# Rows and u stored by block, dt turned back once and doubled by a DMA, sums in 64x64 tiles, and two of three GpSimd products merged, in a four-direction state-space scan with an expert layer

## The chip, the core and the metric

One core of a Trainium2 chip runs the whole program. The metric is device time in microseconds (us). The engines are TensorE (PE in the rows; PEld is its weight load), VectorE (DVE), ScalarE (ACT), GpSimd (POOL) and SyncE (SP), which only issues the DMAs. They run beside each other and wait for one another by semaphores.

## The reference, cut to what matters

Four images of 32x32 pixels (1024 tokens) with 384 channels go through two layers; the change touches the first. Of it the part that matters here is a scan over the tokens in K=4 directions, with 192 inner channels and 16 states for each channel:

```python
x_hwwh = jnp.stack([x_flat, x_t], 1)                 # the tokens in row order and in column order
xs = jnp.concatenate([x_hwwh, jnp.flip(x_hwwh, -1)], 1)
x_dbl = jnp.einsum('bkdl,kcd->bkcl', xs, x_proj_w)
dts, Bs, Cs = jnp.split(x_dbl, [R, R + N], axis=2)   # R = 24, N = 16
dts = jax.nn.softplus(jnp.einsum('bkrl,kdr->bkdl', dts, dt_projs_w) + dt_projs_b)
# for every token t of a direction:
#   h = h * exp(d_t * A) + (d_t * u_t) * B_t          h: 192 channels x 16 states
#   y_t = sum over the 16 states of h * C_t  (+ D * u_t)
y = out_y[:, 0] + inv_y[:, 0] + wh_y + invwh_y       # the four directions added in one order
```

Ahead of it stand a group norm, a projection and a 3x3 convolution with silu; behind it a layer norm, a gate, a projection, and then the second layer (group norm, router over 4 experts, two products with a gelu between).

## The kernel before, in words

The program has three parts, each ended by all engines: `head`, `scan` and `tail`.

`head` works on two pairs of images. VectorE runs the convolution (nine taps for each of three channel groups, called kinds), ScalarE makes `xc` of it with silu, and GpSimd writes a second copy `xct` in column order (L513). SyncE stores both to DRAM as `u`. TensorE makes the rows dt, B and C of all directions from them (`x_proj`), ScalarE copies them to `dbl`, which has two buffers (`take_xd`, L399), and SyncE stores them as `xd`.

`scan` has 16 units: image b, orientation o, direction s. In a unit, channels lie in three groups of 64, and the 16 states in eight pairs; the partitions of a tile hold 64 channels times 2 states, and the columns are the 1024 tokens. So a unit has 24 steps (pair n, group g), and step s goes through five engines:

- ScalarE, `decay`: a = exp(dup * A), two steps ahead, where `dup` is dt with its 64 channels on both halves of the partitions.
- TensorE, `spread_b` (L693): the input term goes to `pb` in PSUM, two buffers, in 32 products with 64x64 tiles of the array. It waits until the scan of two steps before is done.
- VectorE, `step_h` (L884): `tensor_tensor_scan` over the tokens writes `h` (nine buffers, three pairs).
- GpSimd, `times_c` (L917): h times the row of C, which SyncE has loaded to all partitions (`crow`, three buffers).
- TensorE, `add_y` (L709, L713): the halves of the partitions are added and summed over the states in PSUM (`py`, `py2`), with the 128x64 matrix `mask` as weights, in two products of 512 columns. It runs LAG = 7 steps behind the spread.

What one unit needs of the next is made in between, in chunks with a fixed slot (the step in which TensorE does them, behind the spread and the sum): "Z" (dt before softplus, tokens on the partitions, slots 0 to 3), "BT" (B turned, slot 4), "UT" (u turned, slots 5 to 8, every second unit), and "DUP" (dt turned back and doubled, six chunks in slots 17 to 22). All chunks share one PSUM tile `pm`, which ScalarE empties (L751). Token t lies in block t mod 8, so `tokens` reads every eighth column. Softplus lies on VectorE in steps 9 to 14 (L851 to L860), and `times_u` (L866), which multiplies dt by u for the next unit, in step 15. GpSimd also makes half of the block-diagonal matrices `dd` of B in four-state pieces (`build_d`, L591), behind its steps 4 and 13; ScalarE makes the other half row by row (L776).

Every engine works in the order of its program. SyncE's queue in `scan` runs over the pairs n: it loads the row of C for pair n when GpSimd is done with pair n-3, and in between the rows and u of later units.

## Time and profile before

| | us |
|---|---|
| median of 2 runs (1805.83 to 1827.79) | 1816.81 |
| the profiled execution, its own time | 1818.39 |
| its span, first to last instruction | 1816.5 |
| TensorE busy in the span | 1542.4 (85%) |
| VectorE busy | 1283.5 (71%) |
| GpSimd busy | 1087.0 (60%) |
| ScalarE busy | 977.0 (54%) |

The span has the head up to 159 us, the preparation of the first unit up to 222 us, the 16 units up to some 1453 us, and the tail. Times are of one execution; a group of rows below says which view it comes from. "Granted clock" is the share of TensorE's full speed (2.4 GHz) that it was given in a stretch; it is either 1 or 0.5 at any moment.

### The profile page before, as it was taken

The numbers are of one execution on the slowest core, as the hardware profiler recorded it, in microseconds if no ns is written. First come the engines' busy times: TensorE is split into PE (matmuls) and PEld (weight loads), VectorE is DVE, ScalarE is ACT, GpSimd is POOL, SyncE is SP. The second block draws the span as 40 slices with busy tenths as digits, with TensorE's granted clock in tenths as the row PEclk, the third lists the DMA queues.
The fourth block names the chain that finished last, engine by engine and source line by source line (L and its number), as shares of the span: only waits on it lengthen the run. The fifth ranks groups of instructions, "written<-read, shape, count | busy, mean of one in ns | idle before, by whom it ended". The sixth has DMA issues, their size and how long they took to land. (4 is left out here: it accounts for less than half of the span.)

```text
span 1816.5 us, 68355 instructions
## 1 busy us (share of the span) xinstructions
PE 1542.4 (85%) x31560; PEld 972.2 (54%) x31560; DVE 1283.5 (71%) x1082; ACT 977.0 (54%) x1892; POOL 1087.0 (60%) x462
## 2 busy tenths in 40 slices
PE   7897489797987979789697888969798949989998
PEld 6653356464554646556465555646455524545565
DVE  4880387978788788887869878887888995442311
ACT  2323576675766667676676757667676421121212
POOL 0111088887888888888878877888888950020000
PEclk8897589999999999999999989999999967876989
DMA  8225013222222222212222222222222350010201
GB/s 322 95 98 205 1 50 82 78 81 71 61 60 65 76 82 79 79 52 65 67 74 79 78 72 59 65 67 81 71 78 62 129 225 2 1 70 1 70 26 44
DMA packets 47598, 141.76 MB, mean 78 GB/s; under 512 B 7991, under 2 KB 16695, under 8 KB 46801
## 3 DMA queue, kind: packets, MB, share of 16 engines
q1 hardware_dynamic: 47312, 137.39, 24.5%
q8 instruction: 248, 4.06, 1.0%
q14 instruction: 38, 0.30, 0.1%
HBM read 104.86 MB, written 32.51 MB: 76 GB/s over the span
## 5 line engine op out<-in xcount | busy, mean ns | idle before, releaser
L917 POOL TENSOR_TENSOR s_h<-s_h,s_crow 128x1024 f32<-128x1024 f32 x384 | 926.6, 2431 | 249.4 <-DVE s_h L884 247.5
L884 DVE TENSOR_TENSOR_SCAN s_h<-s_a,s_pb 128x1024 f32<-128x1024 f32 x384 | 868.5, 2278 | 228.3 <-PE s_pb L693 198.2
L693 PE MATMUL s_pb<-k_area,s_dtut 64*64 64x64 f32 x24576 | 482.9, 226 | 160.3 <-DVE s_h L884 139.2
L693 PEld LDWEIGHTS s_pb<-k_area,s_dtut 64*64 64x64 f32 x24576 | 427.5, 139 | 341.7 <-DVE s_h L884 200.6
L792 ACT ACTIVATE s_a<-s_dup,s_aneg 128x1024 f32<-128x1024 f32 x384 | 437.2, 1139 | 68.7 <-DVE s_h L884 68.7
L709 PE MATMUL s_py<-s_h,k_mask 128*64 128x512 f32 x1024 | 285.5, 634 | 26.3 <-ACT y_y L798 13.7
L776 ACT ACTIVATE k_area<-k_mask,s_bt 128x64 f32<-128x64 f32 x1024 | 281.6, 337 | 0.0
L675 PEld LDWEIGHTS s_pm<-k_eye,y_y 64*64 64x64 f32 x3072 | 103.9, 142 | 97.0 <-issue 92.6
L713 PE MATMUL s_py<-s_h,k_mask 128*64 128x512 f32 x512 | 148.1, 652 | 0.4 <-POOL s_h L917 0.4
L751 ACT COPY s_dup<-s_pm 128x512 f32<-128x512 f32 x96 | 56.2, 586 | 157.4 <-PE s_pm L675 157.4
L591 POOL TENSOR_TENSOR k_area<-s_bt,k_mask 128x2048 f32<-128x2048 f32 x32 | 115.9, 3623 | 33.3 <-ACT s_bt L751 33.3
L675 PE MATMUL s_pm<-k_eye,y_y 64*64 64x64 f32 x3072 | 117.5, 229 | 16.0 <-DVE y_y L860 11.8
L655 PEld LDWEIGHTS s_pm<-k_wdt,k_rows 25*128 25x128 f32 x256 | 66.6, 325 | 56.0 <-issue 50.6
L655 PE MATMUL s_pm<-k_wdt,k_rows 25*128 25x192 f32 x256 | 84.3, 452 | 7.7 <-PEq L119 4.3
L513 POOL COPY h_xct<-h_xc 128x1024 f32<-128x1024 f32 x6 | 13.8, 2329 | 122.4 <-ACT h_xc L393 122.4
L1256 POOL TENSOR_TENSOR t_gated<-t_yt,t_sz 128x256 f32<-128x256 f32 x16 | 13.2, 824 | 118.5 <-DVE t_yt L1302 118.5
L1220 ACT COPY t_out<-t_small 128x384 f32<-128x384 f32 x32 | 15.2, 478 | 123.9 <-PE t_small L1162 123.9
L1134 PE MATMUL t_big<-t_xn,k_w 128*128 128x512 f32 x144 | 80.2, 718 | 0.0
L768 ACT ACTIVATE s_pm<-y_y 128x512 f32<-128x512 f32 x48 | 28.6, 596 | 93.6 <-DVE y_y L860 93.5
L709 PEld LDWEIGHTS s_py<-s_h,k_mask 128*64 128x64 f32 x1024 | 52.8, 138 | 48.2 <-ACT y_y L798 14.1
L751 ACT COPY y_y<-s_pm 128x384 f32<-128x384 f32 x64 | 30.6, 478 | 77.1 <-PE s_pm L655 77.1
L1159 PE MATMUL t_small<-k_w,k_area 128*128 128x384 f32 x192 | 68.3, 492 | 0.0
(156 smaller groups left out, 1413.6 us busy)
## 6 DMA issues: line engine op xcount, KB each, us to landing
s_crow<-scratch_xd SPq DMA_DIRECT2D x256, 256.0 KB, 4.0
k_area<-in_x_dram SPq DMA_DIRECT2D x4, 1536.0 KB, 7.5
scratch_xt<-h_xt SPq DMA_DIRECT2D x4, 1536.0 KB, 10.5
k_u<-scratch_u SPq DMA_DIRECT2D x12, 512.0 KB, 4.8
y_y<-scratch_y SPq DMA_DIRECT2D x4, 1536.0 KB, 10.4
k_area<-scratch_xt SPq DMA_DIRECT2D x4, 1536.0 KB, 8.4
out_dram<-t_out SPq DMA_DIRECT2D x32, 192.0 KB, 1.9
scratch_xd<-h_dbl SPq DMA_DIRECT2D x8, 512.0 KB, 2.6
```

What stands on the lines that cost most here:

```text
L591: tt(dd[:, rows_n].rearrange("p n k j -> p (n k) j"), bt[:, u % 2, rows_n].rearrange("p n k -> p (n k)").unsqueeze(2).broadcast_to(shape), ...
L655: mm = pe.matmul(pm[:, x * DI:(x + 1) * DI], tokens(rows[0:R + 1], 2 * i + x), wdt[:, o + 2 * s], start=True, stop=True)
L675: mm = pe.matmul(pm[par * HALF:(par + 1) * HALF, blk::BLK], dt_of[here, blk, g * HALF:(g + 1) * HALF], eye[here, here], start=True, stop=True)
L693: mm = pe.matmul(pb[par * HALF:(par + 1) * HALF, step % 2, r * BANK + blk:(r + 1) * BANK:BLK], dtut[here, u % 2, blk, g * HALF:(g + 1) * H ...
L709: mm = pe.matmul(py[g * HALF:(g + 1) * HALF, q], mask[:], h[:, at + g, q], start=first, stop=last)
L713: mm = pe.matmul(py2[lh * HALF:(lh + 1) * HALF], mask[:], h[:, at + 2, q], start=first, stop=last)
L751: nc.scalar.copy(dst, src).then_inc(chunk_taken, 1)
L776: row = nc.scalar.activation(dd[:, n, blk], mask[:], ACT.Identity, scale=bt[:, u % 2, n, blk:blk + 1])
L792: nc.scalar.activation(a[:, step % RING], dup[:, u % 2, g], ACT.Exp, scale=aneg[:, col:col + 1]).then_inc(a_ready, 1)
L884: nc.vector.tensor_tensor_scan(h[:, step % (TRIPLES * CG), f], a[:, step % RING, f], pb[:, step % 2, f], 0.0, ALU.mult, ALU.add).then_inc( ...
L917: nc.gpsimd.tensor_tensor(h[:, at], h[:, at], crow[:, n % CROWS], ALU.mult).then_inc(hc_ready, 1)
L1134: mm = pe.matmul(big_of("F1", b, j)[:, q], w1[:, c, j * P:(j + 1) * P], xn[:, b % 2, c, q], start=(c == 0), stop=(c == NC - 1))
```

## The change

- In the head, the columns of the stored rows `xd` and of a new DRAM tensor `ub` are in block order, so that `tokens` reads 128 neighbouring columns. ScalarE writes `dbl` in two copies in place of one (dt and B by block, C as it was). GpSimd makes six more copies for each pair of images (`xb`, two buffers), and SyncE stores them as `ub` ahead of the rows; `u` itself is stored in row order only.
- "DUP" has four chunks, slots 16 to 19: eight transpositions each, of 64 tokens by 128 channels (the first two) or by 64 (the last two). ScalarE copies each 64 channels once, and a DMA from SBUF to SBUF writes them to the other half of the partitions; `decay` waits for it. SyncE issues it between two rows of C, and waits there for ScalarE's copies.
- `add_y` uses 64x64 tiles with the identity as weights: four products of 512 columns, the two halves of the partitions going to different banks of PSUM. A part waits for the part before it.
- `times_c` takes groups 0 and 1 of a pair in one instruction of 2048 columns, and group 2 in one of 1024. `build_d` follows pairs 1 and 4.
- `step_h` waits, for the first group of a pair already, until all three parts of the sums of three pairs before are done (before: two parts for groups 0 and 1).

The core of the diff (left out: the layout of `wx`, names of semaphores, waits at the end of the head):

```diff
-    return order + [("DUP", i) for i in range(2 * CG)]
+    return order + [("DUP", i) for i in range(4)]
...
-    return {"Z": 0, "BT": 4, "UT": 5, "DUP": 17}[what] + i
+    return {"Z": 0, "BT": 4, "UT": 5, "DUP": 16}[what] + i
...
+                for kind in range(KIND):
+                    sp.wait_ge(xc_ready, pair * KIND + kind + 1)
+                    sp.dma_start(d["u"][pair, kind], xc[:, kind]).then_inc(u_out, 16)
+                for o in range(2):
                     for kind in range(KIND):
-                        sp.wait_ge(ready, pair * KIND + kind + 1)
-                        sp.dma_start(d["u"][pair, o, kind], t[:, kind]).then_inc(u_out, 16)
+                        i = (pair * 2 + o) * KIND + kind
+                        sp.wait_ge(xb_ready, i + 1)
+                        sp.dma_start(d["ub"][pair, o, kind], xb[:, i % 2]).then_inc(ub_out[i % 2], 16)
...
+                need(act, xb_ready, 2 * KIND * pair)
...
-                nc.scalar.copy(dbl[:, i % 2], big[use_p(pair, k) % 2][:]).then_inc(xd_taken, 1)
+                src = big[use_p(pair, k) % 2]
+                nc.scalar.copy(dbl[0:3 * PR, i % 2].rearrange("p (k j) -> p k j", k=BLK), by_block(src[0:3 * PR]))
+                nc.scalar.copy(dbl[3 * PR:P, i % 2], src[3 * PR:P, :]).then_inc(xd_taken, 1)
...
+                for o, t in enumerate((xc, xct)):
+                    for kind in range(KIND):
+                        i = (pair * 2 + o) * KIND + kind
+                        pool.wait_ge(xct_ready, KIND * (pair + 1))
+                        need(pool, ub_out[i % 2], 16 * (i // 2))
+                        nc.gpsimd.tensor_copy(xb[:, i % 2].rearrange("p (k j) -> p k j", k=BLK), by_block(t[:, kind]))\
+                          .then_inc(xb_ready, 1)
...
-            return t[:, blk::BLK]
+            return t[:, blk * P:(blk + 1) * P]
...
-                need(sp, hc_ready, CG * (n - CROWS + 1))
+                need(sp, hc_ready, 2 * (n - CROWS + 1))
...
+            def double(u, groups):
+
+                for g in groups:
+                    sp.wait_ge(chunk_taken, CHUNK[u, "DUP", 1 if g < 2 else 3] + 1)
+                    have = slice(HALF, P) if g == 1 else slice(0, HALF)
+                    lack = slice(0, HALF) if g == 1 else slice(HALF, P)
+                    sp.dma_start(dup[lack, u % 2, g], dup[have, u % 2, g]).then_inc(dup_in[g], 16)
...
+                    if n == 7 and u + 1 < UNITS:
+                        double(u + 1, range(CG))
...
-                    for x in range(2):
-                        blk = 2 * i + x
-                        pe.transpose(pm[:, x * DI:x * DI + P], tokens(u01[:], blk), eye[:])
-                        for lh in range(2):
-                            part = slice(lh * HALF, (lh + 1) * HALF)
-                            mm = pe.matmul(pm[part, x * DI + P:(x + 1) * DI], tokens(u2[part], blk), eye[part, part],
-                                           start=True, stop=True)
+                    for lh in range(2):
+                        part = slice(lh * HALF, (lh + 1) * HALF)
+                        for x in range(2):
+                            blk = 2 * i + x
+                            pe.matmul(pm[part, x * DI + P:(x + 1) * DI], u2[part, blk * HALF:(blk + 1) * HALF], eye[part, part],
+                                      start=True, stop=True)
+                        mm = pe.transpose(pm[:, lh * DI:lh * DI + P], tokens(u01[:], 2 * i + lh), eye[:])
...
-                    g, r = i // 2, i % 2
+                    r, chans = i % 2, slice(0, P) if i < 2 else slice(P, DI)
                     here = slice(r * HALF, (r + 1) * HALF)
                     for blk in range(BLK):
-                        for par in range(2):
-                            mm = pe.matmul(pm[par * HALF:(par + 1) * HALF, blk::BLK], dt_of[here, blk, g * HALF:(g + 1) * HALF],
-                                           eye[here, here], start=True, stop=True)
+                        mm = pe.transpose(pm[0:chans.stop - chans.start, blk::BLK], dt_of[here, blk, chans], eye[here, here])
...
-                if part < 2:
-                    pe.wait_ge(hc_ready, CG * n + 2)
-                    q = halves()[part]
-                    for g in range(2):
-                        mm = pe.matmul(py[g * HALF:(g + 1) * HALF, q], mask[:], h[:, at + g, q], start=first, stop=last)
-                else:
-                    pe.wait_ge(hc_ready, CG * n + 3)
-                    for lh, q in enumerate(halves()):
-                        mm = pe.matmul(py2[lh * HALF:(lh + 1) * HALF], mask[:], h[:, at + 2, q], start=first, stop=last)
+                pe.wait_ge(hc_ready, 2 * n + (1 if part == 0 else 2))
+                need(pe, y_added, CG * n + part)
+                for r in range(2):
+                    here = slice(r * HALF, (r + 1) * HALF)
+                    into = (part + r) % CG
+                    opens, closes = first and part == (0, 0, 1)[into], last and part == (2, 1, 2)[into]
+                    for x in range(2):
+                        if into < 2:
+                            dst, src = py[x * HALF:(x + 1) * HALF, halves()[into]], h[here, at + x, halves()[into]]
+                        else:
+                            dst, src = py2[x * HALF:(x + 1) * HALF], h[here, at + 2, halves()[x]]
+                        mm = pe.matmul(dst, eye[here, here], src, start=opens, stop=closes)
...
-                    dst, src = dup[:, u % 2, g, r * BANK:(r + 1) * BANK], pm[:]
+                    cols = halves()[i % 2]
+                    if i < 2:
+                        nc.scalar.copy(dup[HALF:P, u % 2, 1, cols], pm[HALF:P])
+                    dst, src = dup[0:HALF, u % 2, 0 if i < 2 else 2, cols], pm[0:HALF]
...
-                    act.wait_ge(chunk_taken, CHUNK[u, "DUP", 2 * g + 1] + 1)
+                    act.wait_ge(dup_in[g], 16 * (u + 1))
...
-                need(dve, y_added, CG * (n - TRIPLES) + (2 if g < 2 else 3))
+                need(dve, y_added, CG * (n - TRIPLES + 1))
...
-            def times_c(step):
-                n = step // CG
-                at = step % (TRIPLES * CG)
-                if step % CG == 0:
-                    pool.wait_ge(crow_in[n % CROWS], 32 * (n // CROWS + 1))
-                pool.wait_ge(h_ready, step + 1)
-                nc.gpsimd.tensor_tensor(h[:, at], h[:, at], crow[:, n % CROWS], ALU.mult).then_inc(hc_ready, 1)
+            def times_c(n, groups):
+                at, c = n % TRIPLES * CG, crow[:, n % CROWS]
+                pool.wait_ge(crow_in[n % CROWS], 32 * (n // CROWS + 1))
+                pool.wait_ge(h_ready, CG * n + groups.stop)
+                here = h[:, at + groups.start:at + groups.stop]
+                nc.gpsimd.tensor_tensor(here, here, c.unsqueeze(1).broadcast_to([P, groups.stop - groups.start, L]),
+                                        ALU.mult).then_inc(hc_ready, 1)
...
-                    if i == 4:
+                for n in range(NP):
+                    times_c(u * NP + n, range(0, 2))
+                    times_c(u * NP + n, range(2, CG))
+                    if n == 1:
                         build_d(pool, nc.gpsimd.tensor_tensor, u, 3, d_pool)
-                    if i == 13 and u + 1 < UNITS:
+                    if n == 4 and u + 1 < UNITS:
                         build_d(pool, nc.gpsimd.tensor_tensor, u + 1, 1, d_pool)
```

## Rows read from the trace of the kernel before

**Rows 1.** The scan among the costliest groups: busy us, mean ns | idle before, releaser.
```profile
L884 DVE TENSOR_TENSOR_SCAN s_h<-s_a,s_pb 128x1024 f32<-128x1024 f32 x384 | 868.5, 2278 | 228.3 <-PE s_pb L693 198.2
```
**Rows 2.** Two units in windows: PE, PEld, DVE, ACT, POOL busy, clock, DMA share, GB/s.
```profile
454.20:531.20 77.00, 67.56 (x1890) 43.81 (x1889) 64.52 (x38) 53.06 (x109) 65.22 (x26) 1.00 0.23 60
531.20:613.20 82.00, 66.90 (x1850) 41.83 (x1850) 64.39 (x39) 53.83 (x108) 65.06 (x26) 0.94 0.27 76
```
**Rows 3.** Timeline of VectorE in the clean unit: start, us, work, count, idle before.
```profile
...
470.42 2.29 DVE L884 TENSOR_TENSOR_SCAN s_h<-s_a,s_pb 128x1024 f32<-128x1024 f32 x1 [0.79 <-PE s_pb L693]
...
483.76 2.29 DVE L884 TENSOR_TENSOR_SCAN s_h<-s_a,s_pb 128x1024 f32<-128x1024 f32 x1 [1.04 <-PE s_pb L693]
...
504.82 2.28 DVE L884 TENSOR_TENSOR_SCAN s_h<-s_a,s_pb 128x1024 f32<-128x1024 f32 x1
509.97 6.63 DVE L884 TENSOR_TENSOR_SCAN s_h<-s_a,s_pb 128x1024 f32<-128x1024 f32 x3
```
**Rows 4.** Timeline of TensorE, a step with a Z chunk.
```profile
302.32 1.16 PE L693 MATMUL s_pb<-k_area,s_dtut 64*64 64x64 f32 x64
303.42 1.08 PE L709 MATMUL s_py<-s_h,k_mask 128*64 128x512 f32 x4
304.42 1.27 PE L655 MATMUL s_pm<-k_wdt,k_rows 25*128 25x192 f32 x4
305.62 1.10 PE L693 MATMUL s_pb<-k_area,s_dtut 64*64 64x64 f32 x59
```
**Rows 5.** TensorE elsewhere: two projections of the head, and B turned.
```profile
93.78 5.74 PE L302 MATMUL h_big<-h_xn,h_win 128*128 128x512 f32 x13
...
114.09 8.07 PE L317 MATMUL h_pz<-h_win,h_xn 128*128 128x192 f32 x48
...
168.30 1.06 PE L659 MATMUL s_pm<-k_eye,k_rows 16*128 16x16 f32 x8 [0.57 <-ACT y_y L751]
```
**Rows 6.** Timelines of VectorE and GpSimd around one times_u.
```profile
261.73 2.28 DVE L884 TENSOR_TENSOR_SCAN s_h<-s_a,s_pb 128x1024 f32<-128x1024 f32 x1
...
270.94 3.03 DVE L866 TENSOR_TENSOR s_dtut<-y_y,s_ut 128x1536 f32<-128x1536 f32 x1
...
264.09 2.38 POOL L917 TENSOR_TENSOR s_h<-s_h,s_crow 128x1024 f32<-128x1024 f32 x1 [1.08 <-DVE s_h L884]
266.42 3.63 POOL L591 TENSOR_TENSOR k_area<-s_bt,k_mask 128x2048 f32<-128x2048 f32 x1
270.00 15.62 POOL L917 TENSOR_TENSOR s_h<-s_h,s_crow 128x1024 f32<-128x1024 f32 x6
```
**Rows 7.** Durations by line: ns min/median/max, first and last start.
```profile
L866 DVE TENSOR_TENSOR s_dtut<-y_y,s_ut x16: 1757/3031/3037, 193.6 to 1375.1; 128x1536 f32<-128x1536 f32 x16
...
L1256 POOL TENSOR_TENSOR t_gated<-t_yt,t_sz x16: 719/836/919, 1479.9 to 1610.0; 128x256 f32<-128x256 f32 x16
...
L1257 POOL TENSOR_TENSOR t_gated<-t_yt,t_sz x16: 451/565/762, 1480.6 to 1610.7; 128x128 f32<-128x128 f32 x16
```
**Rows 8.** Timelines of the head: GpSimd's copies, VectorE's taps, ScalarE's silu.
```profile
101.67 3.07 POOL L513 COPY h_xct<-h_xc 128x1024 f32<-128x1024 f32 x1 [18.86 <-ACT h_xc L393]
132.55 1.98 POOL L513 COPY h_xct<-h_xc 128x1024 f32<-128x1024 f32 x1 [27.81 <-ACT h_xc L393]
...
96.34 11.96 DVE L444 SCALAR_TENSOR_TENSOR h_acc<-h_xpad,h_conv_p,h_acc 128x1024 f32<-128x1024 f32 x8
...
120.23 10.53 DVE L444 SCALAR_TENSOR_TENSOR h_acc<-h_xpad,h_conv_p,h_acc 128x1024 f32<-128x1024 f32 x8
...
134.91 2.18 ACT L393 ACTIVATE h_xc<-h_acc,h_conv_p 128x1024 f32<-128x1024 f32 x2
```
**Rows 9.** ScalarE before the first unit: DUP copies, rows of dd; then the DMA of C's rows.
```profile
198.34 0.58 ACT L751 COPY s_dup<-s_pm 128x512 f32<-128x512 f32 x1 [2.07 <-PE s_pm L675]
...
209.46 11.55 ACT L776 ACTIVATE k_area<-k_mask,s_bt 128x64 f32<-128x64 f32 x48
...
s_crow<-scratch_xd SPq DMA_DIRECT2D x256, 256.0 KB, 4.0
```

More of the change, by code:

```diff
@@ L100, in load_rows, with load_u @@
     rows = keep["rows"]
-    sp.dma_start(rows[0:R], d["xd"][b, o, 2 * PR + s * PR:2 * PR + s * PR + R]).then_inc(shared["rows_in"], 16)
-    sp.dma_start(rows[PR:PR + N], d["xd"][b, o, s * PR:s * PR + N]).then_inc(shared["rows_in"], 16)
-def load_u(sp, d, keep, shared, b, o):
+    sp.dma_start(rows[0:R], d["xd"][b, o, s * PR:s * PR + R]).then_inc(shared["rows_in"], 16)
+    sp.dma_start(rows[PR:PR + N], d["xd"][b, o, 2 * PR + s * N:2 * PR + (s + 1) * N]).then_inc(shared["rows_in"], 16)
+def load_u(sp, d, keep, shared, b, what):
     part = slice(b % 2 * HALF, (b % 2 + 1) * HALF)
-    sp.dma_start(keep["u01"][:], d["u"][b // 2, o, b % 2]).then_inc(shared["u_in"], 16)
-    for lh, q in enumerate(halves()):
-        sp.dma_start(keep["u2"][lh * HALF:(lh + 1) * HALF], d["u"][b // 2, o, 2, part, q]).then_inc(shared["u_in"], 16)
+    src = d["u"][b // 2] if what == "skip" else d["ub"][b // 2, ("flat", "turned").index(what)]
+    sp.dma_start(keep["u01"][:], src[b % 2]).then_inc(shared["u_in"], 16)
+    for lh in range(2):
+        dst, rest = keep["u2"][lh * HALF:(lh + 1) * HALF], src[2, part]
+        if what == "skip":
+            sp.dma_start(dst, rest[:, halves()[lh]]).then_inc(shared["u_in"], 16)
+        else:
+            sp.dma_start(dst.rearrange("c (k j) -> c k j", k=BLK),
+                         rest.rearrange("c (k r j) -> c k r j", k=BLK, r=2)[:, :, lh]).then_inc(shared["u_in"], 16)
 def head(nc, d, keep, keep_from, shared):
@@ L137, in head @@
         xct = sb("xct", [P, KIND, L])
+        xb = sb("xb", [P, 2, L])
         zt = sb("zt", [P, TT, 2 * DI])
@@ L172, in head @@
         u_out = sem("u_out")
+        xb_ready = sem("xb_ready")
+        ub_out = [sem(f"ub_out{i}") for i in range(2)]
         xd_done = sem("xd_done")
@@ L235, in _ @@
                     load_rows(sp, d, keep, shared, 0)
-                    load_u(sp, d, keep, shared, 0, 0)
+                    for i in range(2):
+                        sp.wait_ge(ub_out[i], 16 * KIND)
+                    load_u(sp, d, keep, shared, 0, "flat")
                 store_z(pair)
-                for o, (t, ready) in enumerate(((xc, xc_ready), (xct, xct_ready))):
+                for kind in range(KIND):
+                    sp.wait_ge(xc_ready, pair * KIND + kind + 1)
+                    sp.dma_start(d["u"][pair, kind], xc[:, kind]).then_inc(u_out, 16)
+                for o in range(2):
                     for kind in range(KIND):
-                        sp.wait_ge(ready, pair * KIND + kind + 1)
-                        sp.dma_start(d["u"][pair, o, kind], t[:, kind]).then_inc(u_out, 16)
+                        i = (pair * 2 + o) * KIND + kind
+                        sp.wait_ge(xb_ready, i + 1)
+                        sp.dma_start(d["ub"][pair, o, kind], xb[:, i % 2]).then_inc(ub_out[i % 2], 16)
                 for k in range(PROJ):
@@ L249, in _ @@
             sp.wait_ge(u_out, U_STORED * PAIRS)
+            for i in range(2):
+                sp.wait_ge(ub_out[i], 16 * KIND * PAIRS)
             for i in range(2):
@@ L390, in silu_conv @@
                 need(act, u_out, U_STORED * pair)
-                need(act, xct_ready, KIND * pair)
+                need(act, xb_ready, 2 * KIND * pair)
                 need(act, xd_done, PROJ * pair)
@@ L510, in _ @@
                     pool.wait_ge(xc_ready, pair * KIND + kind + 1)
-                    need(pool, u_out, U_STORED * pair)
                     need(pool, xd_done, PROJ * pair)
@@ L549, in scan @@
         crow_in = [sem(f"crow_in{i}") for i in range(CROWS)]
+        dup_in = [sem(f"dup_in{g}") for g in range(CG)]
         chunk_done = sem("chunk_done")
@@ L1500, in lay_out @@
         w = xw[2 * r:2 * r + 2]
-        wx[:, 0, :, r * PR:(r + 1) * PR] = w[:, 0:P, R:]
-        wx[:, 0, :, (2 + r) * PR:(2 + r) * PR + R] = w[:, 0:P, 0:R]
-        for rows in (slice(0, HALF), slice(HALF, P)):
-            wx[:, 1, rows, r * PR:(r + 1) * PR] = w[:, P:, R:]
-            wx[:, 1, rows, (2 + r) * PR:(2 + r) * PR + R] = w[:, P:, 0:R]
+        for at, part in ((r * PR, slice(0, R)), (2 * PR + r * N, slice(R, R + N)), (3 * PR + r * N, slice(R + N, R + 2 * N))):
+            cols = slice(at, at + part.stop - part.start)
+            wx[:, 0, :, cols] = w[:, 0:P, part]
+            wx[:, 1, 0:HALF, cols] = wx[:, 1, HALF:P, cols] = w[:, P:, part]
     o["wx"] = np.ascontiguousarray(wx.reshape(4, P, P).transpose(1, 0, 2))
```

24 lines of the change are left out of this document (13 added, 11 removed).

## The prediction

> **What bounds the kernel now.** I read first the costliest groups, then one unit in windows, then VectorE's and TensorE's timelines of that unit. The groups show that the scan on VectorE was kept waiting for TensorE's spread for 198.2 us in all [rows 1]. The windows show why the shares of busy time say little: in a clean unit of 77.0 us TensorE is busy 67.6, GpSimd 65.2 and VectorE 64.5 [rows 2]; none is full, so they must take turns at being the limit. VectorE's timeline cuts the unit, which begins at 454.2, into stages [rows 3]: steps 0 to 4 (Z and BT chunks) end at 470.42, 3.24 us a step, each scan waiting for TensorE; steps 5 to 8 (UT) end at 483.76, 3.34 a step, again TensorE; steps 9 to 14 (softplus) end at 504.82, 3.51 a step with VectorE back to back; step 15, with times_u, takes 5.15; steps 16 to 23 (DUP) take the 21.2 us to the end of the unit. Three scans in a row take 6.63, so a scan costs 2.2 when nothing is late. VectorE alone would need 24 x 2.2, 7.9 for softplus and 2.95 for times_u, some 63.7 of the 77.0. The rest, 13 us, is TensorE's, in the steps that hold chunks.
>
> **TensorE per step.** In a step with a Z chunk the starts lie 1.10 (spread to sum), 1.00 (sum to Z) and 1.20 (Z to spread) apart, 3.30 in all, which is the scan's step [rows 4]. A sum is two rounds of 512 columns. Thirteen matmuls of 512 columns on the whole array follow one another at (5.74 - 0.6)/12 = 0.43 us [rows 5], so two rounds are worth 0.86 and 0.14 goes elsewhere, as the tile shape changes to 128x64 and back. The spread gives up something on its side too: its records end 0.06 after the sum has begun. With the same 64x64 tiles on both I take 1.00 for the spread and 0.88 for the sum, 1.88 for a plain step instead of 2.10. The bounds are 1.80 and 2.10 (no gain). The Z chunk reads its weights from neighbouring columns instead of every eighth: the head does four matmuls of 192 columns with such weights in 4 x 8.07/48 = 0.67 [rows 5], and two changes of shape are left, so I take 1.0 (0.8 to 1.2). BT: eight transpositions with 128 columns of weights take 1.06 [rows 5]; I take 0.95. UT keeps its number of shape changes and puts a half's two products behind each other: 3.34 - 2.10 = 1.25, unchanged (1.0 to 1.4). DUP drops from six chunks of 16 products to four of eight transpositions; the first two are like BT's, 1.0, and the last two have half the columns, 0.5 (bounds 0.5 and 1.2 for each).
>
> **By stage.** Steps 0 to 4: 5 x 1.88 + 4 x 1.0 + 0.95 = 14.35, less the 0.9 by which TensorE, no longer late in steps 20 to 23, is ahead when the unit begins: 13.5 for 16.2, a gain of 2.7 (0 to 3.5). Steps 5 to 8 with UT: 4 x 3.13 = 12.5, but the scan of step 9 now waits for the sum of its own slot, 1.0 more: 13.5 for 13.3. Units without UT have VectorE's or ScalarE's taking of y there; no change. Steps 9 to 14: VectorE's, no change. Steps 16 to 23: TensorE needs 8 x 1.88 + 2 x 1.0 + 2 x 0.5 = 18.0, of which the first spread, sum and DUP lie under step 15, so VectorE decides, 8 x 2.2 = 17.6 and 0.3 for the new wait: 17.9 for 21.2, a gain of 3.3 (1 to 3.6).
>
> The **new wait of step_h**: the first scan of a pair needs the sums of slot 3n. In a plain step spread, sum and the sum's end of 0.2 come to 2.1, under VectorE's 2.2: nothing. Behind a chunk the scan comes about 1 us later; TensorE is the limit there and makes it up within the pair, so it is in the stage sums. Behind this wait stand softplus and times_u; they lie in steps with slack. A part of the sums waits for the part before it, which ended one step earlier: nothing.
>
> **The doubling by DMA.** SyncE waits for the last DUP copy (slot 19, taken about step 20), and a load of this size from DRAM lands in 4.0 us [rows 9], two steps: step 22. The exponential for step 24 is issued in step 22. That is cover, of less than a step; without it each us late is a us per unit. Queued behind SyncE's wait are the next unit's first rows of C, which GpSimd needs behind scan 25: four steps. ScalarE's copies keep their number of six and their columns.
>
> **GpSimd and step 15.** times_u takes 1.757 at its fastest, in the preparation, and 3.03 in the units [rows 7], where it starts in the middle of a product of GpSimd that runs from 270.00 to 272.4 [rows 6]: it waits for that instruction's end. So what GpSimd does at that moment sets step 15. times_u starts 6.93 behind the end of scan 13 (264.01), and VectorE's part of that doesn't change [rows 6]. Now GpSimd starts the merged product of groups 0 and 1 there, 0.08 to 0.14 after the scan, then group 2 (start to start 2.33), then build_d with 3.63. Products of 128 and 256 columns take at least 0.451 and 0.719 [rows 7], 2.09 ns a column; so 2048 columns take 2.38 + 1024 x 0.00209 = 4.52, at most 2 x 2.38 = 4.76, and 0.05 less from start to start. build_d would start 6.88 to 7.18 behind the scan, nearly all of it behind times_u's 6.93. I take it that times_u comes first and waits only for the last of group 2: 1.85 instead of 3.03, step 15 gains 1.2. A gain for GpSimd's own time (65.2 a unit, then some 63) is worth nothing, as it waits for scans.
>
> The Trainium skill, GPSIMD Engine Reference, section Elementwise, gives 4.50 us for 2048 columns; by that build_d would start at 6.92, a hair ahead. SBUF — State Buffer, section Who interferes with whom, says that VectorE with two inputs in SBUF and a GpSimd read exclude each other, and that whoever issued first keeps the port for its whole instruction; the 3.03 agrees. By these two the result is the first rival.
>
> **Head and ends.** One of GpSimd's copies took 3.07 beside VectorE's taps and 1.98 alone, and the eight taps beside it 11.96 instead of 10.53: 1.43 lost per copy [rows 8]. The first pair's six new copies fall on the second pair's taps, in a row, and two later xct copies with them: eight times 1.4 to 1.9, about 14, so the taps end at 145 instead of 130.8. The last silu ended at 137.1 [rows 8] and now ends near 146: 9 us. Behind the second pair's last xct come six copies of 2 us, two at a time waiting for their stores, and SyncE stores the rows only after them; the projections that they lie beside took most of that time before. I take 8. Head: +17 (5 to 25). Preparing the first unit: six DUP rounds of 2.65 [rows 9] become four of about 2.5, -6; the doubling lies under ScalarE's 11.55 [rows 9]. At the end the last merged product starts later: +4.
>
> **The sum.** A unit with UT gains 2.7 - 0.2 + 1.2 + 3.3 = 7.0; I take 6.5, as VectorE can't pass from stage to stage without loss. The sixteenth unit prepares nothing, so 15 x 6.5 = 97. From the profiled execution's own time, which is 1.6 over the median: 1818.4 - 97 + 17 - 6 + 4 = 1736. Half-clock stretches as in the second window (0.94, 82.0 us) [rows 2] are taken as they are; TensorE will have more idle time, so up to 1 us a unit may be added.
>
> **Rivals.** (1) build_d starts just ahead of times_u. Then times_u waits for 3.6 of it and takes 5.2; step 15 takes 7.3, 3.4 more than forecast; 15 x 3.4 = 51, and some 8 for TensorE's lower clock after a longer idle stretch: 1795. For it: tens of nanoseconds decide. Against it: only the low end of the rows' range gets there. (2) Slower: the four tiles of a sum don't run side by side, and a sum takes two times 0.88, 1.75. A plain step is 2.75 on TensorE; steps 0 to 8 take 9 x 2.75 + 4.95 + 2.5 = 32.2, steps 9 to 15 stay at 25.0, steps 16 to 23 take 25.0: 82.2 for 77.0, 15 x 5.2 = 78, and 15 for head and ends: 1911. It decides from about 1.3 us a sum. Against it: the spreads run four tiles at once with the same partition halves, 64 products in 1.16 [rows 4]. The Trainium skill, TensorEngine Tiling (Array Packing), section Restrictions and Gotchas, says that different row tiles can't access one PSUM bank at the same time; the change sends the halves to different banks, so by it 1736 stands. (3) The doubling lands a step or two late: 4 x 15 = 60 back, 1796.
>
> **How the numbers follow.** Forecast 1736, chance 0.52; rival 1, 0.30; rival 2, 0.07; rival 3, 0.06; tile shape worth nothing (2.10 a plain step, some 2.6 less gain a unit, 1775), 0.05. The range is 1700 to 1810: from a head that costs 5 and somewhat faster chunks, up to rival 1 with 15 of the clock on top; rival 2 is left out. Measurement tells 2% from nothing, so faster means under 1780: 0.52 nearly whole and the low part of the others, 0.58; slower 0.08; within, 0.34.
>
> **What would show it.** In the profile after: 1.9 from spread to spread in plain steps; sums of four 64x64 products right behind the spread; steps 0 to 4 in 13.5, 16 to 23 in 17.9 with no wait for TensorE; times_u near 1.85 (forecast) or 5.2 (rival 1); exponentials that never wait for the DMA; the first instruction of the scan near 176. I am wrong if sums last over 1.3, or if build_d starts first.

## The result, and the profile after

The changed kernel takes 1736.49 us (median of 11 runs, 1714.22 to 1758.53); the kernel before, beside it, 1820.02 (10 runs). The ratio is 0.952, 95% interval 0.947 to 0.956: faster, by 84 us. The forecast was 1736. The ratio takes the faster executions alone (7 of the 11 and 9 of the 10), and the profiled one of the changed kernel, 1746.40 with a span of 1744.3 for 1816.5, is among the slower.

A sum that comes out right can be made of terms that don't. This table sets the terms beside the two traces; the stages are read from the starts of the scans, as means over the first 15 units.

| us | before | after | gain | forecast gain |
|---|---|---|---|---|
| first instruction of the scan part | 159.3 | 182.1 | -22.8 | -17 |
| from there to the first scan | 62.9 | 56.5 | 6.4 | 6 |
| a unit, steps 0 to 4 | 16.2 | 13.7 | 2.5 | 2.7 |
| steps 5 to 8 | 13.02 | 13.26 | -0.2 | -0.2 |
| steps 9 to 14 | 21.05 | 21.06 | 0 | 0 |
| step 15 | 5.15 | 3.85 | 1.3 | 1.2 |
| steps 16 to 23 | 23.15 | 20.4 | 2.75 | 3.3 |
| a unit in all | 78.56 | 72.25 | 6.3 | 6.5 |
| last unit, first to last scan | 50.1 | 57.4 | -7.3 | 0 |
| last scan's start to the end | 365.9 | 364.6 | 1.3 | -4 |

The 15 units give 94.7 (15 x 6.31); with -22.8, 6.4, -7.3 and 1.3 these make the 72.2 of the spans, but for rounding; the forecast's terms make 82. The last row says nothing of the change: the same stretch is 347 to 378 us in the traces of other kernels that end alike.

The groups (busy us, mean ns | idle before, releasers), different shapes apart, are those of [rows 1, 7]:

```profile
L930 DVE TENSOR_TENSOR_SCAN s_h<-s_a,s_pb 128x1024 f32<-128x1024 f32 x384 | 864.0, 2277 | 157.4 <-PE s_py L757 84.2 <-PE s_pb L734 48.3 <-ACT s_a L838 22.1
L962 POOL TENSOR_TENSOR s_h<-s_h,s_crow 128x2048 f32<-128x2048 f32 x128 | 583.3, 4557 | 173.7 <-DVE s_h L930 173.7
L962 POOL TENSOR_TENSOR s_h<-s_h,s_crow 128x1024 f32<-128x1024 f32 x128 | 303.7, 2372 | 0.7 <-DVE s_h L930 0.7
L622 POOL TENSOR_TENSOR k_area<-s_bt,k_mask 128x2048 f32<-128x2048 f32 x32 | 139.4, 4357 | 31.4 <-ACT s_bt L797 31.4
L912 DVE TENSOR_TENSOR s_dtut<-y_y,s_ut 128x1536 f32<-128x1536 f32 x16 | 27.7, 1734 | 0.0
```

The scan's wait for the spread fell from 198.2 to 48.3, but a wait for the sums, 84.2, has come. times_u takes 1.73 in every unit. A merged product takes 4.56, where 4.52 was worked out.

Two units in windows, a clean one and a bad one, against [rows 2]:

```profile
895.10:965.00 69.90, 58.63 (x1825) 36.88 (x1825) 62.59 (x37) 53.65 (x109) 63.21 (x19) 1.00 0.32 87
1105.70:1183.50 77.80, 57.28 (x1785) 36.09 (x1785) 62.83 (x37) 53.84 (x107) 67.73 (x20) 0.96 0.34 93
```

VectorE's timeline of the clean unit, against [rows 3]:

```profile
895.05 4.46 DVE L930 TENSOR_TENSOR_SCAN s_h<-s_a,s_pb 128x1024 f32<-128x1024 f32 x2 [1.33 <-PE s_py L757]
899.71 2.29 DVE L930 TENSOR_TENSOR_SCAN s_h<-s_a,s_pb 128x1024 f32<-128x1024 f32 x1 [0.20 <-PE s_pb L734]
903.47 6.67 DVE L930 TENSOR_TENSOR_SCAN s_h<-s_a,s_pb 128x1024 f32<-128x1024 f32 x3 [1.47 <-PE s_py L757]
911.86 4.47 DVE L930 TENSOR_TENSOR_SCAN s_h<-s_a,s_pb 128x1024 f32<-128x1024 f32 x2 [1.73 <-PE s_py L757]
917.01 2.29 DVE L930 TENSOR_TENSOR_SCAN s_h<-s_a,s_pb 128x1024 f32<-128x1024 f32 x1 [0.68 <-PE s_pb L734]
921.02 2.29 DVE L930 TENSOR_TENSOR_SCAN s_h<-s_a,s_pb 128x1024 f32<-128x1024 f32 x1 [1.73 <-PE s_py L757]
...
942.08 2.28 DVE L930 TENSOR_TENSOR_SCAN s_h<-s_a,s_pb 128x1024 f32<-128x1024 f32 x1
944.28 1.73 DVE L912 TENSOR_TENSOR s_dtut<-y_y,s_ut 128x1536 f32<-128x1536 f32 x1
945.92 11.27 DVE L930 TENSOR_TENSOR_SCAN s_h<-s_a,s_pb 128x1024 f32<-128x1024 f32 x5
957.66 6.64 DVE L930 TENSOR_TENSOR_SCAN s_h<-s_a,s_pb 128x1024 f32<-128x1024 f32 x3 [0.46 <-PE s_py L757]
965.03 2.29 DVE L930 TENSOR_TENSOR_SCAN s_h<-s_a,s_pb 128x1024 f32<-128x1024 f32 x1 [0.73 <-PE s_py L757]
```

Scans now come in groups of three, one pair at a time: the first of a pair waits for the sums. Steps 0 to 8 take 921.02 - 895.05 = 26.0 (forecast 27.0), steps 16 to 23 take 965.03 - 945.92 = 19.1 (forecast 17.9).

TensorE's timeline in the same unit, from the second Z chunk to the first UT, against [rows 4]:

```profile
897.64 0.91 PE L698 MATMUL s_pm<-k_wdt,k_rows 25*128 25x192 f32 x4
898.48 1.16 PE L734 MATMUL s_pb<-k_area,s_dtut 64*64 64x64 f32 x64
899.47 1.04 PE L757 MATMUL s_py<-s_h,k_eye 64*64 64x512 f32 x8
900.44 0.91 PE L698 MATMUL s_pm<-k_wdt,k_rows 25*128 25x192 f32 x4
...
906.03 0.67 PE L702 MATMUL s_pm<-k_eye,k_rows 16*128 16x16 f32 x8
906.62 1.16 PE L734 MATMUL s_pb<-k_area,s_dtut 64*64 64x64 f32 x64
907.60 1.04 PE L757 MATMUL s_py<-s_h,k_eye 64*64 64x512 f32 x8
908.46 0.39 PE L709 MATMUL s_pm<-k_eye,k_u 64*64 64x64 f32 x4
```

Spread to sum 0.98, sum to the next work 0.86: a plain step is 1.84 (forecast 1.88). A step with a Z chunk is 2.80, so Z adds 0.96 (1.0); BT adds 0.59 (0.95). The four tiles of a sum do run side by side.

### The profile page after: what moved, and what is told of

It reads as the page before. It is cut to its first block and busy times, and to the rows that moved or that the text cites. A ratio compares the mean times of both kernels' runs of the same rounds, so it can differ in the third digit from the quotient of the medians.

```text
span 1744.3 us, 66737 instructions
## 1 busy us (share of the span) xinstructions
PE 1417.7 (81%) x30536; PEld 874.1 (50%) x30536; DVE 1268.3 (73%) x1082; ACT 983.2 (56%) x1900; POOL 1092.4 (63%) x346
## 5 line engine op out<-in xcount | busy, mean ns | idle before, releaser
L962 POOL TENSOR_TENSOR s_h<-s_h,s_crow 128x2048 f32<-128x2048 f32 (+1 forms) x256 | 878.6, 3465 | 174.3 <-DVE s_h L930 174.3
L930 DVE TENSOR_TENSOR_SCAN s_h<-s_a,s_pb 128x1024 f32<-128x1024 f32 x384 | 864.0, 2277 | 157.4 <-PE s_py L757 84.2
L757 PE MATMUL s_py<-s_h,k_eye 64*64 64x512 f32 x3072 | 426.5, 610 | 30.8 <-ACT y_y L844 15.6
L622 POOL TENSOR_TENSOR k_area<-s_bt,k_mask 128x2048 f32<-128x2048 f32 x32 | 139.4, 4357 | 31.4 <-ACT s_bt L797 31.4
L757 PEld LDWEIGHTS s_py<-s_h,k_eye 64*64 64x64 f32 x3072 | 90.9, 138 | 42.7 <-issue 16.5
L1267 ACT COPY t_out<-t_small 128x384 f32<-128x384 f32 x32 | 15.2, 479 | 123.9 <-PE t_small L1209 123.9
L536 POOL COPY h_xct<-h_xc 128x1024 f32<-128x1024 f32 x6 | 15.2, 2535 | 110.6 <-ACT h_xc L415 110.6
L468 DVE SCALAR_TENSOR_TENSOR h_acc<-h_xpad,h_conv_p,h_acc 128x1024 f32<-128x1024 f32 x48 | 75.8, 1578 | 1.7
L698 PEld LDWEIGHTS s_pm<-k_wdt,k_rows 25*128 25x128 f32 x256 | 45.2, 207 | 62.0 <-issue 56.4
L698 PE MATMUL s_pm<-k_wdt,k_rows 25*128 25x192 f32 x256 | 66.4, 384 | 8.9 <-PEq L130 5.4
L717 PEld LDWEIGHTS s_pm<-k_eye,y_y 64*64 64x64 f32 (+1 forms) x512 | 34.9, 127 | 64.5 <-issue 60.7
L1256 ACT ACTIVATE k_area<-t_big,k_b 128x1024 f32<-128x1024 f32 x12 | 13.4, 1114 | 78.8 <-PE t_big L1181 78.7
L717 PE MATMUL s_pm<-k_eye,y_y 64*64 64x64 f32 (+1 forms) x512 | 44.6, 230 | 15.0 <-DVE y_y L906 11.8
```

The costliest lines, as they stand in the source:

```text
L468: eng.scalar_tensor_tensor(out, view, w, out, ALU.mult, ALU.add).then_inc(convolved[kind], 1)
L622: tt(dd[:, rows_n].rearrange("p n k j -> p (n k) j"), bt[:, u % 2, rows_n].rearrange("p n k -> p (n k)").unsqueeze(2).broadcast_to(shape), ...
L698: mm = pe.matmul(pm[:, x * DI:(x + 1) * DI], tokens(rows[0:R + 1], 2 * i + x), wdt[:, o + 2 * s], start=True, stop=True)
L717: mm = pe.transpose(pm[0:chans.stop - chans.start, blk::BLK], dt_of[here, blk, chans], eye[here, here])
L757: mm = pe.matmul(dst, eye[here, here], src, start=opens, stop=closes)
L930: nc.vector.tensor_tensor_scan(h[:, step % (TRIPLES * CG), f], a[:, step % RING, f], pb[:, step % 2, f], 0.0, ALU.mult, ALU.add).then_inc( ...
```

## The experiments

Ratios are to the kernel before, with 95% intervals. "Gaps" are stretches over 0.95 us from the start of one matmul to that of the next, within one spread or one sum, up to the last scan: nothing is waited for inside these, so the engine should not stop there.

**Undoing one part at a time.** First the sums:

```diff
-for r in range(2): ...                       # four 64x64 products, weights eye
+if part < 2: for g in range(2): mm = pe.matmul(py[g...], mask[:], h[:, at + g, q], ...)
+else: for lh, q in enumerate(halves()): mm = pe.matmul(py2[lh...], mask[:], h[:, at + 2, q], ...)
```

> The changed kernel with the sums alone put back: two products of 512 columns in 128x64 tiles with the mask as weights, and the scan's earlier wait with them. Theory A (TensorE's step sets steps 0 to 8, and nearly sets steps 16 to 23): a plain step goes back from 1.84 to 2.10 us and each chunk pays a change of tile shape again; 9 steps at 0.3 to 0.5 and 8 steps at 0.3, some of it in VectorE's shadow, 4 us a unit: 60 us over the changed kernel, 1795, ratio 0.987. Theory B (the gain came from DUP and GpSimd, the sums only left the path): at most 1 us a unit, 1750, ratio 0.962.

1719.69 us, ratio 0.943 (0.935 to 0.951). Both theories missed: without this part of the change the kernel is not slower, and perhaps faster. In steps 0 to 4 it loses, as A said, but half as much (14.5 instead of 13.7), and steps 16 to 23 take 18.1 instead of 20.4. The end of a unit in its timeline of VectorE:

```profile
993.66 8.81 DVE L927 TENSOR_TENSOR_SCAN s_h<-s_a,s_pb 128x1024 f32<-128x1024 f32 x4
1002.65 8.82 DVE L927 TENSOR_TENSOR_SCAN s_h<-s_a,s_pb 128x1024 f32<-128x1024 f32 x4 [0.17 <-PE s_pb L734]
```

Eight scans nearly end to end, as forecast for the changed kernel. And the gaps are 2, of 2.3 us in all; the changed kernel has 25, of 38.2, the one before 9, of 14.1. In three more traces with the scan part of TensorE unchanged (act_copies and the two small_op runs below) they make 28.5 to 40.8 us.

Then GpSimd's products:

```diff
-times_c(n, range(0, 2)); times_c(n, range(2, CG))   # build_d behind pairs 1 and 4
+times_c(step)                                       # build_d behind steps 4 and 13
```

> The changed kernel with GpSimd's products alone put back: one per step, build_d behind steps 4 and 13. Theory A (GpSimd matters only by what it does when times_u starts): times_u meets a running product again and takes 3.0 instead of 1.73 us, step 15 takes 5.1 instead of 3.85, 15 x 1.25 = 19 us: 1755, ratio 0.964; steps 16 to 23 stay near 18.5. Theory B (GpSimd's lateness holds the sums, and through them the scans, in steps 16 to 23 and 0 to 8): its single products come earlier to TensorE, and the waits of the scan for the sums (84 us) shrink: 1735 or less, ratio 0.953 or less.

1784.68 us, ratio 0.981 (0.973 to 0.988): 48 us slower than the changed kernel, where A said 19. Step 15 is 5.16, as A said; that is 1.3 of the 3.9 us that a unit grows. What comes with it shows in TensorE's timeline behind a step 15:

```profile
982.94 1.46 PE L734 MATMUL s_pb<-k_area,s_dtut 64*64 64x64 f32 x64 [2.58 <-DVE s_h L930]
984.09 2.01 PE L757 MATMUL s_py<-s_h,k_eye 64*64 64x512 f32 x8
986.03 1.06 PE L717 MATMUL s_pm<-k_eye,y_y 64*64 64x64 f32 x8
```

TensorE has waited 2.58 us for a scan, and a sum takes 2.01 instead of 1.04. From 40 us behind the first scan to the first scan of the last unit, the granted clock is at 0.5 for 133 us in 25 stretches; in the changed kernel for 51 us in 9. By estimate, 82 us more at half the clock cost TensorE at most 41 us, 2.7 a unit, which is the size of the other 2.6. That they are the whole of it isn't shown, and a long step 15 alone doesn't bring them about: the kernel before, with 5.15, has 65 us in 15.

Then DUP:

```diff
-return order + [("DUP", i) for i in range(4)]         # slots 16 to 19, and double()
+return order + [("DUP", i) for i in range(2 * CG)]    # slots 17 to 22, no DMA
```

> The changed kernel with DUP alone put back: six chunks of 16 products in slots 17 to 22, no doubling by DMA. Theory A (TensorE's work decides): a DUP step takes 2.8 to 3.0 us again instead of 2.2 to 2.75, 0.6 x 6 = 3.6 us a unit, less what VectorE gains elsewhere: 1785, ratio 0.981. Theory B (the doubling's transfers hold up TensorE's instructions at the end of a unit, where the trace shows it idle between products of one spread while it waits for nothing): these gaps over 0.95 us sum to 38 us in the changed kernel and 14 in the one before; without the transfers they fall to 14 or less, and the time is 1755, ratio 0.964. If only the number of products per us matters for the gaps, they fall too, but only in slots 17 to 22.

1805.01 us, ratio 0.989 (0.985 to 0.993): 68 us slower than the changed kernel, more than A. Steps 16 to 23 take 23.6 instead of 20.4, and the first scan comes 7.5 later. B is refuted: without the doubling there are 23 gaps, of 33 us, and old_sums, which has it, has 2. DUP is the part of the change worth most.

Then the order in DRAM:

```diff
-return t[:, blk * P:(blk + 1) * P]      # and the copies xb, the stores ub
+return t[:, blk::BLK]
```

> The changed kernel with the order of the rows and of u alone put back: tokens in every eighth column, no copies by block in the head. Theory A: the head is 23 us shorter (first instruction of the scan at 159 instead of 182, and the half-clock stretch of the projections gone), and a Z chunk takes 1.20 instead of 0.95 us, 1 us a unit in steps 0 to 4: -23 + 15 = 1729, ratio 0.950. Theory B (VectorE sets steps 0 to 4 already): the Z chunks cost nothing, 1715, ratio 0.942. Theory C (the reads of every eighth column cost more than the trace of before showed): 2 us a unit or more, 1745, ratio 0.959.

1742.46 us, ratio 0.958 (0.953 to 0.962): no difference from the changed kernel that the intervals show. A's sizes hold, 24.0 us at the first scan and 1.25 in steps 0 to 4, 1.4 a unit in all, and they cancel.

**The wait of the scan for the sums.**

```diff
-LAG = 7
+LAG = 6
```

> The changed kernel with LAG 6 in place of 7: each sum one step earlier, so that the sums which the scan of a pair waits for lie one slot ahead of that scan and not in its own slot. Theory A (the new wait of the scan for the sums, 84 us in the trace, is lost time): most of the 84 us goes, and what is left is TensorE's own lateness; 2 us a unit, 30 us: 1706, ratio 0.938. Theory B (TensorE is late there anyway, the wait only changes its name from the sums to the spread): steps 0 to 8 keep their 26 us, the wait for the spread grows by what the wait for the sums loses: 1730 to 1740, ratio 0.951. Theory C (GpSimd's product isn't ready one step earlier, so TensorE waits for it in order and the spreads behind it come late): slower than the changed kernel, 1750 or more.

1736.43 us, ratio 0.949 (0.941 to 0.958): B, by the time. Waits of VectorE (us in all, times, longest):

```profile
DVE s_h L930 <- PE s_pb L734: 117.9, 140, 8.0
```

The wait for the sums is gone, and that for the spread has grown from 48.3 to 117.9, so 14.6 of the 132.5 were saved. Most of the 84.2 was a name for TensorE's lateness, but not all. In the changed kernel 24.7 of it is the wait of a unit's first scan, which ends steps 16 to 23; here that scan waits 4.4 (for the spread), and steps 16 to 23 take 18.7 instead of 20.4, although their gaps stay (16, of 22.7 us; in the changed kernel 15, of 24.2). Steps 0 to 8 give back half of this, 27.8 instead of 26.9.

**TensorE's own instructions.** What are the gaps? The longest of the changed kernel stands in the bad unit above:

```profile
1175.64 0.60 PE L757 MATMUL s_py<-s_h,k_eye 64*64 64x512 f32 x2
1178.92 0.93 PE L757 MATMUL s_py<-s_h,k_eye 64*64 64x512 f32 x2 [2.69 <-issue]
```

TensorE stops between two products of one sum, waiting for nothing that the profile shows. The page lists a DMA queue of its own for instructions (packets, MB, share):

```profile
q8 instruction: 241, 3.95, 1.0%
```

TensorE's records are 61,746, 256 for each of the 241 packets of 16 KB. Numbered in order, 24 of the 25 gaps begin behind an instruction whose number is 192 or 193 modulo 256, and 24 end 1.2 to 1.7 us after a packet landed (here 1177.43 and 1178.92). TensorE had run out of instructions. Two packets never start closer than 3.35 us in this scan, and 5% of the distances are under 3.6. A plain step is 72 matmuls and 72 weight loads; with eight of DUP and their loads it is 160 instructions in a step of VectorE's 2.2 us, so a packet lasts 256/160 x 2.2 = 3.5 us. With the sums of two products it is 152, 3.7 us. By this estimate the second has room over the closest distances, and the first hardly any.

Two kernels move the count. The first takes the kernel with the old sums and issues four products of each spread twice:

```diff
-for blk in range(BLK):
+for blk in [0] + list(range(BLK)):
```

> The kernel old_sums with four of the 32 products of each spread issued twice (the same values to the same place, so that the result is the same): 72 matmul records a step, as with the sums in 64x64 tiles, in place of 68. By TensorE's time alone four products of 64 columns are 4 x 1.0/32 = 0.12 us a step. Theory A (the idle time inside a spread, in which TensorE waits for nothing, follows the number of its instructions): the gaps over 0.95 us rise from 2 us to 25 or more, the scan of a unit's end comes late again, and the time rises by 20 us or more: 1740, ratio 0.956. Theory B (they belong to the sums in 64x64 tiles): gaps stay at 2 to 5 us; 0.12 x 9 steps a unit at most: 1720 to 1735, ratio 0.943 to 0.952.

1754.08 us, ratio 0.963 (0.954 to 0.971): 34 us slower than old_sums. Gaps rise from 2 to 11, 16 us; fewer than A's 25 us, while the time rises more than A said. The step itself grew by 0.12 (spread to sum 1.21 instead of 1.09), so this run shows that gaps come with the count, not what they cost.

The second takes the changed kernel and joins some of its products:

```diff
+if r == 0 and blk == 1: continue
+if r == 0 and blk == 0: dst, src = dst of blocks 0 and 1, dd[here, 2 * n + par, 0:2]
```

> The changed kernel, sums in 64x64 tiles and all, but in each spread the products of the first two blocks of one half are issued as one of 128 columns in place of two of 64: the same columns with 68 matmul records a step in place of 72, as many as old_sums has. It uses the first block's weights for both blocks, so the input term of one block in eight of that half is computed from the wrong tokens. Theory A (TensorE waits for its own instructions: in the changed kernel 24 of 25 gaps end 1.2 to 1.7 us after a packet of the instruction queue has landed, and at instruction numbers that are the same modulo 256): the gaps over 0.95 us fall from 38 us to 10 or less, step 23 from 3.3 to 5.1 us to 2.4, and the time to 1700 to 1715, ratio 0.937. Theory B (the sums in 64x64 tiles and the scan's wait for them cost the end of the unit): gaps may fall, but step 23 stays over 3 us, and the time is 1725 to 1740, ratio 0.951.

1715.29 us, ratio 0.945 (0.939 to 0.951): 21 us under the changed kernel's median at equal columns, at A's upper end, though the intervals of the ratios overlap. The trace says it more clearly: gaps fall to 11, of 13.9; steps 16 to 23 from 20.4 (19.7 to 20.9 in the three traces named above) to 18.8, the wait of a unit's first scan for the sums from 24.7 to 5.3 in all, and step 23 in the units without a gap is 2.40. With the supply out of the way (almost), 64x64 and 128x64 sums are level: 0.945 against old_sums' 0.943.

**Who goes first at step 15.** In the changed kernel times_u starts 0.026 to 0.054 us ahead of build_d in all 15 units.

```diff
 if i == 15:
+    nc.vector.memset(spare[:], 0.0)      # 1 column, then 256
     times_u(u + 1)
```

> The changed kernel with one VectorE instruction that fills a single column (some 0.06 us) ahead of times_u, whose result nobody reads. In the trace times_u starts 0.026 to 0.054 us ahead of build_d in all 15 units, takes 1.73, and build_d takes 5.18. Theory A (whoever starts first keeps the other out for its whole instruction): build_d starts first and takes 3.6, times_u takes 5.2, step 15 goes from 3.85 to 7.3, 15 x 3.4 = 51 us: 1787, ratio 0.982. Theory B (times_u is not held by build_d, or only as long as by a product before, 3.0): step 15 takes 3.9 to 5.2, 0 to 20 us: 1737 to 1757, ratio 0.952 to 0.963. Theory C (GpSimd's 1.5 us a unit given back by a shorter build_d matter as much as step 15): 1765, ratio 0.967.

1746.03 us, ratio 0.959 (0.952 to 0.966). The order didn't turn; step 15 took 3.88. This run tells nothing apart.

> As small_op_first, with a fill of 256 columns in place of one. There the fill had moved times_u by 0.03 us at most, and it still started 0.003 to 0.037 us ahead of build_d in all 15 units, so nothing was told apart; 256 columns should move it by 0.2 to 0.3. Theory A (whoever starts first keeps the other out for its whole instruction): build_d starts first and takes 3.6, times_u takes 5.2, step 15 goes from 3.85 to 7.3, and the time by 15 x 3.4 = 51 us: 1787, ratio 0.980; if VectorE makes some of it up in steps 16 to 23, where it waits for TensorE now, 1765, ratio 0.967. Theory B (times_u isn't held): step 15 takes 4.1, 15 x 0.25 = 4 us: 1740, ratio 0.954.

1747.74 us, ratio 0.960 (0.955 to 0.965). Now build_d starts 0.23 to 0.26 ahead in all 15 units. Two units, GpSimd's row behind VectorE's:

```profile
1024.68 1.69 DVE L913 TENSOR_TENSOR s_dtut<-y_y,s_ut 128x1536 f32<-128x1536 f32 x1
1024.43 5.42 POOL L623 TENSOR_TENSOR k_area<-s_bt,k_mask 128x2048 f32<-128x2048 f32 x1
...
577.87 5.00 DVE L913 TENSOR_TENSOR s_dtut<-y_y,s_ut 128x1536 f32<-128x1536 f32 x1
577.65 3.61 POOL L623 TENSOR_TENSOR k_area<-s_bt,k_mask 128x2048 f32<-128x2048 f32 x1
```

In 13 units times_u still ran at once and build_d took 5.4; in 2 build_d took 3.61 and times_u was held for 5.00, step 15 taking 7.4. A's price is right (7.3), its condition isn't: the one whose record starts first doesn't always win. What turns it stays open: build_d's lead was 0.226 and 0.232 us in the two units, and 0.225 to 0.257 in the others.

**The head.**

```diff
-for o, t in enumerate((xc, xct)):                    # GpSimd, both pairs
+for o, t in enumerate((xc, xct) if pair else ()):    # first pair: block_copy on ScalarE
```

> The changed kernel with the six copies by block of the first pair of images made by ScalarE in place of GpSimd. Theory A (the copies slow VectorE's taps, TensorE then waits 6.7 us for the last silu, and the eight projections run at a granted clock of 0.5 in place of 1): the taps end near 132 instead of 143.4, TensorE doesn't wait, the projections take 17 us instead of 32, and the scan begins near 160 to 165 instead of 182: 18 us, 1718, ratio 0.944. Theory B (the copies of the second pair and their stores hold the end of the head, whatever the taps do): the taps end at 132 but the scan begins at 172 or later: 7 to 10 us, 1728, ratio 0.950. Theory C (TensorE's clock falls there in any case): the taps end at 132, the projections still take 32 us, the scan begins at 170.

1727.31 us, ratio 0.948 (0.941 to 0.954), an interval that overlaps with the changed kernel's. By the trace it is B, though half of A is true. In the changed kernel the taps end at 143.43 (before 130.76 [rows 8]), and then stand, in TensorE's timeline and in two windows of the head (the last three columns are the granted clock, the DMA share and GB/s):

```profile
144.72 2.08 PE L352 MATMUL h_big<-h_xc,h_wx 128*128 128x512 f32 x2 [6.68 <-ACT h_xc L415]
```

```profile
130.00:145.00 15.00, 8.32 (x50) 8.02 (x50) 13.18 (x8) 6.67 (x9) 5.48 (x3) 0.88 0.32 99
145.00:160.00 15.00, 15.00 (x16) 3.71 (x16) 0.00 (x0) 2.44 (x4) 9.66 (x5) 0.50 0.78 314
```

The projections run at a granted clock of 0.5, from 144.72 to 176.8. With the copies on ScalarE the taps end at 130.8 and the projections take 16.8 us; the second window, and then ScalarE's timeline, read

```profile
145.00:160.00 15.00, 15.00 (x32) 4.38 (x31) 0.00 (x0) 4.51 (x5) 7.51 (x4) 1.00 0.76 304
```

```profile
169.20 1.01 ACT L422 COPY h_dbl<-h_big 96x1024 f32<-96x1024 f32 x1 [13.56 <-DMA scratch_xd<-h_dbl]
```

The clock is 1.00, but ScalarE waits 13.56 us for a store and the scan part begins at 176.4: the stores of the rows stand behind the second pair's stores by block. Two delays lay over each other.

**Towards a better version.** The old sums, and the stores of the two kinds mixed:

```diff
+STORES_1 = [("ub", 0), ("ub", 1), ("xd", 0), ("ub", 2), ("xd", 1), ("ub", 3), ("xd", 2), ("ub", 4), ("xd", 3), ("ub", 5)]
```

> The kernel old_sums, with the head's copies of the first pair on ScalarE as in act_copies, and the stores of the rows put between the stores by block, so that ScalarE's copies of the rows don't wait 13.6 us for them. Theory A (the head is held by the order of the stores, and the transfers themselves have room): the first instruction of the scan comes at 165 or earlier in place of 176.4 there and 182 in the changed kernel, and 15 to 20 us come off old_sums: 1702, ratio 0.934. Theory B (the transfers fill the queue's bandwidth at the end of the head, 300 GB/s in the trace): 172 or later, 1710, ratio 0.938.

1707.81 us, ratio 0.939 (0.935 to 0.943). The scan part begins at 164.2, so A for the order of the stores; 12 us came off old_sums in the medians, not 15 to 20, and the intervals touch.

```diff
+NARROW = (6, 7)
+if n % NP in NARROW: ...     # four 64x64 products
```

> As wide_and_head, but pairs 6 and 7 of each unit, whose sums lie in slots 1 to 6 of the next one, where TensorE sets the step, are summed in 64x64 tiles, and the other six pairs in 128x64 tiles. Theory A (64x64 tiles save 0.14 us in each step with a chunk, as steps 1 to 3 show, 2.94 against 2.80, and cost only by the number of TensorE's instructions, of which this adds a quarter of the whole change's): six steps at 0.15 to 0.3, 1 to 1.5 us a unit, gaps over 0.95 us in all below 10 us: 20 us under wide_and_head, 1683, ratio 0.924. Theory B (any instruction more brings the gaps at the end of the unit back): no gain or a loss against wide_and_head, gaps 15 us or more.

1700.61 us, ratio 0.934 (0.930 to 0.938): the fastest, 36 us under the changed kernel. Against wide_and_head the intervals touch, so the gain of the mixed sums, 7 us in the medians, isn't certain. Gaps are 7, of 13 us, between what A and B said.

## Why the prediction came out, and where it was wrong

Its total and most of its stages came out; four of its steps did not. That the total came out to the microsecond is luck: in the traces the terms make 72 us and not 82 (the head lost 6 more and the last unit 7, the units gave 2 less, the end 5 more), and the median execution lies 10 us under the profiled one. Of the 7.0 that its stages give a unit, 0.5 was taken off by judgement; 6.3 came.

- **TensorE per step**: right as work. 1.84, 0.96 and 0.59 for 1.88, 1.0 and 0.95. UT adds 1.21 (1.25).
- **Steps 0 to 8**: 2.3 a unit for 2.5. That the scan of step 9 waits for the sums (1.73) was foreseen.
- **Steps 16 to 23, and with it the worth of the sums: wrong.** "So VectorE decides, 8 x 2.2 = 17.6 and 0.3 for the new wait: 17.9" came from TensorE's busy time and never asked how many instructions it must be fed. The shape of the sums was to bring some 2.6 us a unit; undone alone it costs nothing (1719.69). It saves 0.8 in steps 0 to 4 and loses 0.4 in steps 5 to 8 and 2.35 in steps 16 to 23. That loss takes two things together: instructions that come late, and a first scan of the next unit that waits for the sums. Without most of the gaps 1.6 of it goes (18.8 in fewer), and with the sums a step earlier 1.7 (18.7 in lag6), the gaps still there. So the 0.3 put down for the new wait was too small as well. The mean came near the forecast because steps 16 to 23 of the mean unit before were worse as well, 23.15, than those of the clean one that the sum was built on, 21.2.
- **The new wait of step_h** "in a plain step nothing": nearly. It shows as 0.46 in a few steps. The last unit, which has nothing but plain steps, takes 57.4 for 50.1, where no change was forecast; three gaps in it make 4.7, the wait for the sums 1.3.
- **GpSimd and step 15**: the order and the times were right (1.73; build_d behind it, the merged product 4.56), by a margin of 0.03 us. The part was sized at 1.2 us a unit, with half-clock stretches "taken as they are"; taking it away costs 3.9, with TensorE at half clock for 133 us instead of 51; that this is the whole of the other 2.6 isn't shown.
- **Rival 1**: its price, 7.3, was measured as 7.4 in the two units where it happened. Its condition was too simple. The Trainium skill, SBUF — State Buffer, section Who interferes with whom, has whoever issued first keep the port for the whole instruction; the 5.00 and the 5.4 agree with the holding, while by 13 units, in which the record that starts second went first, a recorded start can't be that moment.
- **Rivals 2 and 3** didn't occur: a sum takes 0.86, and the doubling lands in 3.6 us. The last one, the tile shape worth nothing, came true for the shape, though not for its reason (2.10 a plain step) and not at its price (1775): GpSimd's part, sized at 18 us in all, was worth 48.
- **The head**: 22.8 for 17, in the range. Eight copies cost the taps 12.7 us (14 forecast), the last silu came 7.6 later (9). The 8 us put down to GpSimd's copies and SyncE's stores of the second pair were 15.2, and what set them was TensorE at half clock behind its wait; the stores were hidden beneath. **The end** gave 1.3 instead of -4, and traces differ there by 30.
- **Undone parts don't add**: -17, 48, 68 and 6 us make 105, not 84. A likely reason is that each leaves TensorE with other idle stretches and another number of instructions.

## What to carry to other kernels

Count an engine's instructions beside its columns: splitting a product over four tiles doubles its instructions, and where they are used up faster than they arrive the engine stops in the middle of a sequence, at a fixed number modulo the packet. When the sum agrees with the clock, still take the parts out one by one; here one of four was worth nothing, and leaving most of it out was a step to the fastest kernel. A wait's name in the profile is that of the last releaser: moving a releaser earlier shows, stage by stage, where time and where only the name was there.
